# Eleven look-up steps leave a causal attention, most for the feed-forward behind it; a token attention adds pairs in place and a ternary comparison becomes ScalarE's sign

**Profile.** The page is one execution under the profiler, slowest core; times in us unless marked ns, Lnnn a source line. Parts: engine busy times, 40 slices in busy tenths (PEclk is TensorE's granted clock), DMA queues, the critical chain, the costliest instruction groups (busy, mean ns, idle before and its releaser), DMA issues.

```text
span 593.1 us, 9242 instructions; the slowest of 8 cores (583.5 to 593.1 us)
## 1 busy us (share of the span) xinstructions
PE 483.9 (82%) x3418; PEld 412.3 (70%) x3418; DVE 436.6 (74%) x783; ACT 295.6 (50%) x535; POOL 174.5 (29%) x167
## 2 busy tenths in 40 slices
PE   2797999989699987687678759798488778998894
PEld 2786999879588986565468647687477645555793
DVE  3685889998656778998937876799857776664543
ACT  2462655546245865599946721000035356676531
POOL 0121203595500373633511159137002310000101
PEclk9998999989799998879888996999699899999998
DMA  8478321000001220112102110010001100200001
GB/s 236 150 190 229 107 77 54 2 14 15 27 1 31 71 86 13 62 63 64 62 14 68 41 67 1 27 55 27 1 4 43 55 8 20 80 1 1 1 2 36
DMA packets 12428, 31.23 MB, mean 53 GB/s; under 512 B 2400, under 2 KB 4832, under 8 KB 12000
## 3 DMA queue, kind: packets, MB, share of 16 engines
q1 hardware_dynamic: 10560, 25.27, 14.6%
q0 software_dynamic: 1536, 4.72, 2.2%
q10 hardware_dynamic: 288, 0.66, 0.4%
HBM read 27.75 MB, written 2.88 MB: 52 GB/s over the span
## 4 chain that ended last, share of the span: by engine, by line
PE 49%; DVE 28%; ACT 9%; issue 8%; DMA 3%; POOL 2%; DVEq 0%; POOLq 0%; SPq 0%; ACTq 0%
PE banks L849 9%; DVE all_lut_buffers L563 5%; PE banks L867 4%; PE banks L2335 4%; PE banks L2366 3%; PE banks L2252 3%; ACT a_probs L1535 3%; PE banks L1450 3%; PE banks L2313 2%; PE banks L1422 2%; PE banks L1833 2%; PE banks L1398 2%; PE banks L1371 2%; DVE a_big L1998 2%; DVE all_shared L1953 2%
## 5 line engine op out<-in xcount | busy, mean ns | idle before, releaser
L584 POOL TENSOR_SCALAR all_lut_bit<-all_lut_buffers 128x384 uint8<-128x384 bf16 (+1 forms) x36 | 43.5, 1208 | 110.3 <-DVE all_lut_buffers L563 75.1
L541 ACT ACTIVATE all_lut_buffers<-all_lut_low_bit,all_lut,all_lut_steps 128x384 f32<-128x384 bf16 x96 | 66.0, 704 | 6.7 <-DVE all_lut_buffers L563 6.7
L563 DVE COPY_PREDICATED all_lut_buffers<-all_lut_bit,all_lut_buffers 128x384 f32<-128x384 uint8 x84 | 66.4, 790 | 2.7 <-ACT all_lut_buffers L541 1.5
L709 POOL TENSOR_TENSOR all_rstd<-all_mean_var,all_eps 128x2 f32<-128x2 f32 x16 | 3.3, 208 | 200.8 <-DVE all_mean_var L699 195.8
L1535 ACT ACTIVATE a_probs<-banks 128x1024 f32<-128x1024 f32 (+1 forms) x48 | 45.8, 956 | 16.0 <-PE banks L1422 12.5
L1618 DVE TENSOR_REDUCE a_q_pad<-banks 128x4 f32<-128x1024 f32 x32 | 38.7, 1222 | 13.8 <-PE banks L1398 13.7
L849 PE MATMUL banks<-all_xT,f_act 128*128 128x256 f32 x280 | 45.6, 295 | 2.5 <-DVE all_xT L759 2.5
L849 PE MATMUL banks<-all_xT,f_mul 128*128 128x256 f32 x280 | 43.6, 287 | 0.0
L849 PEld LDWEIGHTS banks<-all_xT,f_act 128*128 128x128 f32 x280 | 38.6, 196 | 3.8 <-DVE all_xT L759 3.6
L1398 PE MATMUL banks<-a_kT,a_qT 128*128 128x512 f32 x96 | 36.0, 448 | 6.4 <-DVE a_q_pad L1616 5.7
L849 PEld LDWEIGHTS banks<-all_xT,f_mul 128*128 128x128 f32 x280 | 38.6, 195 | 0.0
(11 more groups left out here) (230 smaller groups left out, 1236.9 us busy)
## 6 DMA issues: line engine op xcount, KB each, us to landing
all_shared<-in_a_q SPq DMA_DIRECT2D x4, 512.0 KB, 10.6
a__26112_54<-in_a_out SPq DMA_DIRECT2D x3, 512.0 KB, 12.0
all_shared<-in_f_act SPq DMA_DIRECT2D x1, 1024.0 KB, 7.4
all_shared<-in_f_mul SPq DMA_DIRECT2D x1, 1024.0 KB, 10.1
all_shared<-in_f_down SPq DMA_DIRECT2D x1, 1024.0 KB, 13.1
a__26112_54<-in_f_act SPq DMA_DIRECT2D x2, 512.0 KB, 9.4
a__26112_54<-in_f_mul SPq DMA_DIRECT2D x2, 512.0 KB, 7.7
a__26112_54<-in_f_down SPq DMA_DIRECT2D x2, 512.0 KB, 4.1
```

The lines of the kernel that those rows point to most:

```text
L541: self.nc.scalar.activation(self.leaf(c, v), self.low_bit[:, c % 2], ACT.Identity, scale=self.steps[:, v:v + 1], bias=self.lut[:, 2 * v:2 ...
L563: dve.copy_predicated(to, self.bit[:, c % 2, 3 - bit], of).then_inc(self.merged, 1)
L584: pool.tensor_scalar(to, of, self.THRESHOLDS[k], None, ALU.is_ge).then_inc(self.compared, 1)
```

**Starting point.**

| | before |
|---|---|
| time, median of 3 | 592.08 us (591.6 to 592.59) |
| the profiled execution | 594.87 us |
| its span, slowest core (4) | 593.1 us |
| spans of the eight cores | 583.5 to 593.1 us |
| mean granted TensorE clock | 0.930 to 0.939 |
| busy: TensorE, VectorE, ScalarE, GpSimd | 82%, 74%, 50%, 29% of the span |
| chain of waits: TensorE, VectorE, ScalarE | 49%, 28%, 9% of the span |
| one leaf, one fold, on ScalarE | 0.70 us, 0.60 us (median) |
| one merge on VectorE | 0.60 us (median), 0.79 us (mean) |

**Task.**

```python
# block 1: causal attention, 16 heads of 16, rotary embedding
# block 1 feed-forward: three ternary matrices, DIM 256, inner size 1024
def ternary_quant(w):
    scale = jnp.mean(jnp.abs(w)) + EPS
    return jnp.clip(jnp.round(w / scale), -1.0, 1.0) * scale
# block 2 attention: attention among the 16 heads of one token, not among tokens
    q = concat([(cq @ Wcq + bcq).reshape(b, s, H, 16), rope(...)])   # 24 dims
    k = concat([(ckv @ Wck + bck).reshape(b, s, H, 16), rope(...)])
    scores = jnp.einsum('bsid,bsjd->bsij', q, k) * SCALER
    out = jnp.einsum('bsij,bsjd->bsid', softmax(scores), v)
# block 2 feed-forward ("third"): ternary matrices, inner size 704
def _quantize(w):
    return jnp.clip(jnp.round(w / (jnp.mean(jnp.abs(w)) + EPS)), -1.0, 1.0)
# block 3 feed-forward ("fourth"): weights are looked up, inner size 688
    w = lut[idx]          # lut: 16 entries, idx: 3 matrices of 256 x 688
```

**Change tried.**

`LUT_DONE` gives, rounded on 108 steps, 38, 16, 38 and 16 steps to a0, f0, a1 and f1 before, and 39, 16, 27 and 26 after. In a2 the reduction of four products into `some` goes; VectorE adds two of the products onto two others in their own buffer, and TensorE adds up six products of the second eight where it added four and the sum. f2's ternaries are made from ScalarE's sign(raw + half) and one instruction of VectorE (min of (raw > half) and that sign), where VectorE did both. The first `prepare` of a2 stands two steps earlier on every engine, `normalise` 0 two steps earlier as well.

```diff
@@ class TernaryWeights
+    def scalar(self, act, slot, slots):
+        for i in share(slot, slots, self.count) if self.by_sign else ():
+            half = self.matrices[i // 2][2]
+            size, _ = self.columns(i)
+            act.wait_ge(self.loaded[i % self.RING], 16 * (i // self.RING + 1))
+            if i >= self.RING:
+                act.wait_ge(self.done, i + 1 - self.RING)
+            self.nc.scalar.activation(self.below[:, i % self.RING, 0:size], self.raw[:, i % self.RING, 0:size], ACT.Sign,
+                                      bias=half).then_inc(self.compared, 1)
     def vector(self, dve, slot, slots):
...
             dve.wait_ge(self.loaded[i % self.RING], 16 * (i // self.RING + 1))
+            if self.by_sign:
+                dve.wait_ge(self.compared, i + 1)
+                dve.scalar_tensor_tensor(out=ternary[:, columns], in0=raw, scalar=half, in1=below, op0=ALU.is_gt,
+                                         op1=ALU.min).then_inc(self.done, 1)
+                continue
@@ token_stage
-REDUCED = 4
+PAIRED = 2
...
-                ("project", 1), ("rotate", 1), ("bias_residual", 1), ("first_products", 1), ("other_products", 1), ("some", 1),
-                ("scores", 0), ("prepare", 0), ("shift", 0), ("exp", 0), ("scores", 1), ("weigh", 0), ("shift", 1), ("exp", 1),
+                ("project", 1), ("rotate", 1), ("bias_residual", 1), ("first_products", 1), ("prepare", 0), ("other_products", 1), ("some", 1),
+                ("scores", 0), ("shift", 0), ("exp", 0), ("scores", 1), ("weigh", 0), ("shift", 1), ("exp", 1),
...
-                ("first_weighted", 2), ("other_weighted", 2), ("values", 2), ("weigh", 3), ("normalise", 0), ("first_weighted", 3),
+                ("normalise", 0), ("first_weighted", 2), ("other_weighted", 2), ("values", 2), ("weigh", 3), ("first_weighted", 3),
@@ token_stage, tensor: scores
-                own = range(CHUNK) if k == 0 else range(CHUNK - REDUCED)
                 pe.wait_ge(score_made, 2 * n + k + 1)
-                for d in own:
+                for d in range(CHUNK) if k == 0 else range(CHUNK - PAIRED):
+                    if k == 1 and d == CHUNK - 2 * PAIRED:
+                        pe.wait_ge(paired, n + 1)
                     last = pe.matmul(bank, consts["ident"], score_prod[:, (2 * n + k) % SCORE_RING, d], ...)
                 last.then_inc(score_used, 1)
-            pe.wait_ge(some_ready, n + 1)
-            pe.matmul(bank, consts["ident"], some[:, n % 2], ...).then_inc(some_used, 1)
@@ token_stage, vector: add_some
-            dve.tensor_reduce(some[:, n % 2], score_prod[:, (2 * n + 1) % SCORE_RING, CHUNK - REDUCED:].rearrange("p d w -> p w d"), AX.X,
-                              ALU.add).then_inc(some_ready, 1)
+            slot = score_prod[:, (2 * n + 1) % SCORE_RING]
+            first = slot[:, CHUNK - 2 * PAIRED:CHUNK - PAIRED]
+            dve.tensor_tensor(first, first, slot[:, CHUNK - PAIRED:], ALU.add).then_inc(paired, 1)
@@
-LUT_DONE = {"a0": 0.35, "f0": 0.5, "a1": 0.85, "f1": 1.0}
+LUT_DONE = {"a0": 0.362, "f0": 0.511, "a1": 0.755, "f1": 1.0}
@@ f2's ternaries
-                                   lut.buffers[:, 6:8].bitcast(BF16), lambda eng: lut.wait_stored(eng, len(lut.chunks)))
+                                   lut.buffers[:, 6:8].bitcast(BF16), lambda eng: lut.wait_stored(eng, len(lut.chunks)), by_sign=True)
```

More of the change, by code:

```diff
@@ L420, with __init__ @@
     RING = 2
-    def __init__(self, m, name, matrices, raw, below, after):
-        self.matrices, self.raw, self.below, self.after = matrices, raw, below, after
+    def __init__(self, nc, m, name, matrices, raw, below, after, by_sign):
+        self.nc, self.matrices, self.raw, self.below, self.after, self.by_sign = nc, matrices, raw, below, after, by_sign
         self.loaded = [m.sem(f"{name}_loaded{i}") for i in range(self.RING)]
@@ L1729, in token_stage @@
     prod_rope = big.take(2, CHUNK, WIDTH)
-    some = m_.sb("some", [P, 2, WIDTH])
     neg_max = m_.sb("neg_max", [P, 2, heads])
@@ L1745, in token_stage @@
     turned_parts, rotated_ready, rope_used = m_.sem("turned_parts"), m_.sem("rotated_ready"), m_.sem("rope_used")
-    score_made, score_used, some_ready, some_used = m_.sem("score_made"), m_.sem("score_used"), m_.sem("some_ready"), m_.sem("some_used")
+    score_made, score_used, paired = m_.sem("score_made"), m_.sem("score_used"), m_.sem("paired")
     rope_made, rope_ready = m_.sem("rope_made"), m_.sem("rope_ready")
@@ L1835, in scores @@
                 last.then_inc(score_used, 1)
-            pe.wait_ge(some_ready, n + 1)
-            pe.matmul(bank, consts["ident"], some[:, n % 2], start=False, stop=False, skip_group_check=True).then_inc(some_used, 1)
             pe.wait_ge(rope_ready, n + 1)
@@ L1911, in values_hi, with prepare @@
             nc.scalar.copy(oT[:, s, HI], pO).then_inc(oT_hi, 1)
-        return {"set_up": set_biases, "x_split": x_split, "latents": latents, "project": copy_q, "exp": exponentials, "gather": values_hi}
+        def prepare(n):
+            for slot in range(4 * n, 4 * (n + 1)):
+                beside.scalar(act, slot, SLOTS)
+        return {"set_up": set_biases, "x_split": x_split, "latents": latents, "project": copy_q, "exp": exponentials, "gather": values_hi,
+                "prepare": prepare}
     def vector(dve):
@@ L1949, in products @@
             wait(dve, score_used, 2, n, k + 1 - SCORE_RING)
-            wait(dve, some_ready, 1, n, 0)
             dims = slice(CHUNK * k, CHUNK * (k + 1))
@@ L1958, in add_some @@
             dve.wait_ge(score_made, 2 * n + 2)
-            wait(dve, some_used, 1, n, -1)
-            dve.tensor_reduce(some[:, n % 2], score_prod[:, (2 * n + 1) % SCORE_RING, CHUNK - REDUCED:].rearrange("p d w -> p w d"), AX.X,
-                              ALU.add).then_inc(some_ready, 1)
+            slot = score_prod[:, (2 * n + 1) % SCORE_RING]
+            first = slot[:, CHUNK - 2 * PAIRED:CHUNK - PAIRED]
+            dve.tensor_tensor(first, first, slot[:, CHUNK - PAIRED:], ALU.add).then_inc(paired, 1)
         def shift(n):
@@ L2774, in finished, with ternary @@
             return lambda eng: norm.wait_y(eng, SEQS * stage + SEQS - 1)
-        def ternary(mem, layer, first, raw, below, after):
+        def ternary(mem, layer, first, raw, below, after, by_sign=False):
             w = carve(room(OF_FFN, 6144), f"f{layer}", FFN_MATRICES, 1)
@@ L2779, in ternary @@
                          halves[:, 1, first + k:first + k + 1]) for k, n in enumerate(FFN_MATRICES)]
-            return w, TernaryWeights(mem, f"f{layer}_ternary", matrices, raw, below, after)
+            return w, TernaryWeights(nc, mem, f"f{layer}_ternary", matrices, raw, below, after, by_sign)
         def heads_rooms(prefix, places, by_sin):
```

**After the run.** Faster: a run takes 1.1% less time than it did.

The kernel after takes 586.18 us (median of 4 runs, 583.04 to 587.42) where the kernel before takes 592.34 us in the same comparison (median of 4). The ratio is 0.9886 with a 95% interval of 0.9844 to 0.9929, which is 6.7 us less of 592 (4.2 to 9.2); the medians are 6.2 us apart.

The account below looks back on a forecast made before the run. It took ScalarE as the causal attention's limit, and in the token attention TensorE up to 380 us, then nearly only VectorE. 6 - 3 + 3.7 = 6.7 us took 592.1 to 585.4 us, range 580 to 590.

Parts of the forecast that it names:

- the three terms of the prediction: Causal attention 6 us off, second feed-forward 3 us back, token attention 3.7 us off: 6.7 us gained in all.
- The causal attention: 6 us off: Eleven look-up steps leave the causal attention, about 10 us of ScalarE, of which 6 us were taken as gain.
- the price of a step, 0.93 us of ScalarE: In the causal attention a look-up step costs ScalarE one leaf and three eighths of a 0.60 us fold.
- a part for the stage's emptier beginning: Some of the causal attention's about 10 us comes out of its less loaded beginning, so only 6 us count.
- The second feed-forward: 3 us back: Ten added steps bring 9.3 us of ScalarE and about 6 of VectorE; the stage loses only 3 us.
- its way to a slower kernel: Second feed-forward loses all 9.3 us, token attention gains nothing through table loads; ends near 597 us; slower had 0.10.
- most of the moved work fits into gaps: In the second feed-forward most added ScalarE and VectorE work fills gaps, leaving 3 us lost to leaves and merges.
- The token attention: 3.7 us off: Additions for reductions and six comparisons off VectorE save 5.2 and 3.7 us there; only 3.7 us arrive.
- the addition's 0.68 us: In the token attention each of four 1.99 us reductions becomes a 512-element addition bounded at 0.68 us.
- that half of the term, priced at about 2.2 us: In the token attention, comparisons leaving VectorE give 1.2 us and the earlier normalise about 1.
- The fear that sign and exponential would exchange tables: Signs and exponentials take turns with 1.28 us table loads, so the token attention gains nothing; part of the slower case.

**Why the prediction had the right sum from the wrong terms.**

The prediction said 585.4 us and a gain of 6.7; the kernel takes 586.18 us and the ratio gives 6.7. That the sum fits is luck: the three terms of the prediction come to about 1.2 us when they are measured, and a stage that it put at nothing brings the rest.

**The main cause of the gain was not in the prediction.** It is one look-up step that was added to the first attention, to which the prediction gave no term. Before, two of the look-up's merges (VectorE's COPY_PREDICATED, its mask and data in SBUF) began at 146.49 us, as GpSimd started two additions of operands in SBUF. The merges took 5.96 us for two instead of 1.2, TensorE stood idle 4.98 us, and then its granted clock was 0.59 over the next 8 us, so mostly at 1.2 GHz and not 2.4. All eight cores have this gap (4.94 to 5.00 us). With a step more, the merges fall elsewhere and the first attention's stretch is 64.4 us instead of 71.8. With that one step added alone, the kernel became 4.0 us faster (ratio 0.9933, interval 0.9904 to 0.9962). With the merges left where they were and GpSimd's two additions cut from 1024 to 128 columns the stretch is 65.7 us, and the kernel became 5.7 us faster (0.9904, 0.9873 to 0.9935). The second run is what makes this a collision and not a matter of how many steps a stage has. The 1.3 us between the two stretches fit a smaller place of the same kind in the same stage, where a gap of 2.95 us on TensorE became 1.88 with the step more and stayed 2.98 with the narrow additions; no run changes that place alone. The Trainium skill, page "SBUF — State Buffer", section "SBUF: two separate sides", has a rule that fits: of a VectorE operation with two inputs in SBUF and a GpSimd operation that reads SBUF, whichever starts first has a shared port pair for its whole instruction, and the other waits. The trace agrees that one engine stands still beside the other. It differs in who waits and how long: the merge is recorded as starting 0.03 us ahead of GpSimd's first addition, and it took 5.18 us, the length of both additions (2.41 and 2.33 us) and 0.45 us more.

The profile before has the merges at a mean of 0.79 us beside a median of 0.60, and the prediction did not ask which merges made up the difference. The longest stands in the listing of the merges' own line (shortest, median and longest in ns, on core 4):

```profile
L563 DVE COPY_PREDICATED all_lut_buffers<-all_lut_bit,all_lut_buffers x84: 574/595/5146, 67.6 to 340.0; 128x384 f32<-128x384 uint8 x84
```

**The causal attention: 6 us off.** It was 10.6 us with eleven steps gone (91.9 to 81.3), and 8.7 us with ten gone and only the feed-forward behind it changed besides. That is 0.96 and 0.87 us a step: the price of a step, 0.93 us of ScalarE, was right, and the error was to take off a part for the stage's emptier beginning. There, on core 4 of the kernel before, VectorE was nearly full where ScalarE was not:

```profile
core 4: us, PE busy (x) PEld busy (x) DVE busy (x) ACT busy (x) POOL busy (x), PEclk, DMA share, GB/s
240.00:255.00 15.00, 8.34 (x46) 6.68 (x45) 14.77 (x25) 10.16 (x17) 7.78 (x7) 0.87 0.20 63
```

VectorE loses the merges of those steps too. That this is why the beginning gained as well is read from this row and not tested.

**The second feed-forward: 3 us back.** It was 9.2 us, in the kernel after and also with the ten steps moved alone. The prediction had this price too, 9.3 us, but only in its way to a slower kernel. The step that failed is that most of the moved work fits into gaps. On core 6 TensorE waited 11.4 us for the products of VectorE where it had waited 7.1 (before, then after):

```profile
PE banks L867 <- DVE f_h L921: 7.1, 8, 1.6
PE banks L885 <- DVE f_h L939: 11.4, 7, 3.3
```

From mark to mark the stage is 9.4 us longer on this core. TensorE was idle 5.3 us longer, and busy 29.9 us where it had been 25.8, for as many matmuls at a granted clock of 0.81 instead of 0.95. So the lower clock may hold a part of the loss, but a small one: with ten steps moved alone the core had 0.88 and 29.1 us of busy TensorE, and the stage was only 0.5 us shorter (42.45 instead of 42.95 us). Busy shares of 72% on ScalarE and 75 to 90% on VectorE looked like room, but leaves and merges stand in the engines' lists ahead of the activations and products that TensorE waits for, and that seems to be why they found no gap; no run changes their place alone. Together the two stages gave nothing: with the ten steps moved alone the ratio was 0.9996 (0.9981 to 1.0011).

**The token attention: 3.7 us off.** It was 0.2 us longer in the kernel after (89.9 instead of 89.7), and with its change alone the kernel stayed as it was (1.001, 0.999 to 1.0029). The term that failed is the addition's 0.68 us. That is its time alone. Beside GpSimd's multiplications it took 2.14 and 2.97 us with the additions alone in place of the reductions, and four of them took 7.0 to 8.7 us where four reductions took 7.9. One addition of the same size in this stage before, at 397.23 us, did take 0.67 us beside an addition of GpSimd, but it reads one of its operands from a bank, where TensorE leaves its results, and not from SBUF. The reduction reads one operand, and it ran beside the same multiplications at 1.95 to 2.0 us. The prediction replaced an instruction that GpSimd does not touch by one that it holds up. With the reduction back and only the sign and the moved steps kept, the stage was 86.6 us, 3.1 us shorter than before, and the kernel 0.9967 (0.9939 to 0.9995): that half of the term, priced at about 2.2 us, was about right. The additions alone made the stage 1.6 us longer. The two do not add up to the whole (-3.1 and 1.6 against the 0.7 measured with both), and some 2 us of that stay unexplained, twice the noise of the stage. The fear that sign and exponential would exchange tables did not come true: in the kernel after, the signs at 382 and 388 us stand between the exponentials at 371 and 405 us, and there is no table load among them; a core has eight table loads before and after.

So the terms of 6, -3 and 3.7 us were really about 10.6, -9.2 and -0.2, near 1.2 us in all, and the first attention's 7.4 us filled the rest. These are means of eight cores in one profile each; with small differences elsewhere the last mark stands 8.0 us earlier, while the time of the slowest core fell by 6.7.

One thing stays open: the whole change gained 6.7 us and the single step alone 4.0, with the other parts at nothing, and the intervals overlap (0.9844 to 0.9929 and 0.9904 to 0.9962). The mean of the eight cores' spans, over all runs of a kernel, depends less on which core happens to be slowest. It is 587.4 us before (19 runs), 581.1 with the single step (4), 581.4 with the narrow additions (4) and 580.4 for the whole change (4, in another comparison), with standard errors of 0.2 to 0.7 us. By this measure the single step has 6.3 of the 7.0 us, and what is left is within the error.

**What to carry to other kernels.**

Where an instruction's mean is well above its median, find the long ones and see what GpSimd did beside them, before counting how many of them a change adds or removes. Price a replacement by how it runs in its place: on VectorE an operation with one operand in SBUF can be cheaper beside a busy GpSimd than a shorter one with two. Filler work moved between two in-order stages can cost in the second what it gave in the first (here 8.7 us given and 9.2 taken), although both engines had idle time there. And when terms that were guessed separately add up to the measured sum, measure the stages before believing the terms.

**What the runs showed of the hardware.**

- A VectorE operation with two inputs in SBUF stood still while GpSimd worked on SBUF: a merge of 0.60 us took 5.18 us, an addition of 0.69 us took 2.97 us. The merge lost to two GpSimd additions in a row and ended 0.45 us behind the second; with these additions cut to 0.47 and 0.46 us it took 1.37 us. It also struck a VectorE comparison of one f32 input with a bf16 output (2.70 us instead of 0.61, as GpSimd added two operands). VectorE's sum over four columns (TENSOR_REDUCE, 1.99 us) and its products that read one operand from a bank (4.48 us for two) kept their time.
- The waiting moves from one VectorE operation to the next. In the token attention before, a reduction, the comparison and the ternary instruction behind it took 1.99, 0.78 and 2.99 us (5.8); with the addition in place the three took 2.97, 2.70 and 1.02 (6.7).
- A gap of 4.98 us on TensorE was followed by 8 us with a granted clock of 0.59. A gap of 1.16 us at the same place was not: the granted clock stayed 1.00 over 8 us, and two matmuls behind the gap took 1.02 us instead of 1.91.
